# Tensor-product loop of a graph network: spread over 128 rows, and two pairs of VectorE operations merged

## The edit

The two arrays `sh_split` and `pick` get 128 rows instead of 8; the rows beyond 8 are zero, set once. The eight PSUM banks become one tensor, so that one VectorE operation reads two banks. `outer_spread` is one operation instead of two, and `lo` one instead of `lo(0)` and `lo(1)`; it stands where `lo(1)` stood. The counts of the semaphores follow. The stages of ScalarE and their order stay as they are.

```diff
-        bank = [ctx.enter_context(nc.psum_tensor(f"bank{k}", [P, 512], F32)) for k in range(8)]
+        banks = ctx.enter_context(nc.psum_tensor("banks", [P, 8, 512], F32))
+        bank = [banks[:, k, :] for k in range(8)]
...
-            sh_split = [sb(f"sh_split{b}", [8, ST], F32R, ph) for b in range(2)]
-            pick = [sb(f"pick{c}", [8, P], F32R, ph) for c in range(2)]
+            sh_split = [sb(f"sh_split{b}", [P, ST], F32R, ph) for b in range(2)]
+            pick = [sb(f"pick{c}", [P, P], F32R, ph) for c in range(2)]
...
                     def outer_spread(it, i, b):
                         dve.wait_ge(x_out, i + 1)
                         dve.wait_ge(sh_mm, i + 1)
-                        need(dve, lo_out, i * 3 - 4)
-                        for c in range(2):
-                            dve.tensor_tensor(z[b % 2][:, 2 + c, :], bank[SH_BANK + c][:, :], xT[b % 2][:, :], ALU.mult)\
-                               .then_inc(z_ready, 1)
+                        need(dve, lo_out, i * 2 - 3)
+                        dve.tensor_tensor(z[b % 2][:, 2:4, :], banks[:, SH_BANK:SH_BANK + 2, :],
+                                          bcast(xT[b % 2][:, :], 1, 2), ALU.mult).then_inc(z_ready, 1)
...
-                    def lo(k):
-                        def stage(it, i, b):
-                            dve.wait_ge(hi_out, i * 3 + k + 1)
-                            need(dve, a_mm, i * 2 - 2)
-                            c = slice(2 * k, 2 * k + 2)
-                            dve.tensor_tensor(z_lo[b % 2][:, c, :], z[b % 2][:, c, :], z_hi[b % 2][:, c, :].bitcast(F32),
-                                              ALU.subtract).then_inc(lo_out, 1)
-                        return stage
+                    def lo(it, i, b):
+                        dve.wait_ge(hi_out, i * 3 + 2)
+                        need(dve, a_mm, i * 2 - 2)
+                        dve.tensor_tensor(z_lo[b % 2][:, :, :], z[b % 2][:, :, :], z_hi[b % 2][:, 0:4, :].bitcast(F32),
+                                          ALU.subtract).then_inc(lo_out, 1)
...
-                    pipelined(dve, [(product(1), -1), (subtract, -2), (outer_spread, 2), (logits, -1), (weigh, -2), (lo(0), 1),
-                                    (outer, 2), (lo(1), 1), (lo_last, 1), (outer_last, 3), (segment_max, -1),
+                    pipelined(dve, [(product(1), -1), (subtract, -2), (outer_spread, 2), (logits, -1), (weigh, -2),
+                                    (outer, 2), (lo, 1), (lo_last, 1), (outer_last, 3), (segment_max, -1),
                                     (product(0), 0)], RING)
```

More of the change, by code:

```diff
@@ L1294, in gnn @@
             sh = [sb(f"sh{b}", [P, 2, ST], F32, ph) for b in range(2)]
-            sh_split = [sb(f"sh_split{b}", [8, ST], F32R, ph) for b in range(2)]
-            pick = [sb(f"pick{c}", [8, P], F32R, ph) for c in range(2)]
+            sh_split = [sb(f"sh_split{b}", [P, ST], F32R, ph) for b in range(2)]
+            pick = [sb(f"pick{c}", [P, P], F32R, ph) for c in range(2)]
+            split_zero = sem("split_zero")
             sh_last = [sb(f"sh_last{b}", [P, ST // 2], F32, ph) for b in range(2)]
@@ L1355, in load_split @@
                         need(sp, sh_mm, i - 1)
-                        sp.dma_start(sh_split[b % 2][:, :].bitcast(F32), sh_split_tab[bass.ds(i, 1)].rearrange("a k e -> (a k) e"))\
+                        sp.dma_start(sh_split[b % 2][0:8, :].bitcast(F32), sh_split_tab[bass.ds(i, 1)].rearrange("a k e -> (a k) e"))\
                           .then_inc(split_in[b % 2], 16)
                     def load_sh(it, i, b):
-                        need(sp, z_ready, i * 3 - 3)
+                        need(sp, z_ready, i * 2 - 2)
                         for r, f in enumerate(rows_of):
@@ L1393, in store @@
                                      rows[b][:, :, :]).then_inc(rows_out[b], 16)
+                    sp.wait_ge(split_zero, 2)
                     pipelined(sp, [(load_split, 4), (load_sh_last, 4), (load_sh, 3), (load_drow, 2), (load_q, 2), (load_mask, 1), (store, -4), (load_w, 1)], RING)
@@ L1425, in spread_sh @@
                         pe.wait_ge(split_in[b % 2], 16 * (2 * it + b // 2 + 1))
-                        need(pe, z_ready, i * 3 - 1)
+                        need(pe, z_ready, i * 2 - 1)
                         for c in range(2):
@@ L1457, in stage @@
                         def stage(it, i, b):
-                            pe.wait_ge(lo_out, i * 3 + 3)
+                            pe.wait_ge(lo_out, i * 2 + 2)
                             need(pe, kv_ready, i * 2 + q // 2 - 1)
@@ L1503, in take_x @@
                         act.wait_ge(x_mm, i + 1)
-                        need(act, z_ready, i * 3 - 3)
+                        need(act, z_ready, i * 2 - 2)
                         for f in rows_of:
@@ L1513, in stage @@
                         def stage(it, i, b):
-                            act.wait_ge(z_ready, i * 3 + 3)
+                            act.wait_ge(z_ready, i * 2 + 2)
                             need(act, a_mm, i * 2 - 2)
@@ L1579, in _ @@
                 def _(dve):
+                    for b in range(2):
+                        dve.memset(sh_split[b][:, :].bitcast(F32), 0.0).then_inc(split_zero, 1)
                     dve.memset(one[:, :], 1.0).then_inc(max_zero, 1)
@@ L1582, in _ @@
                         dve.tensor_tensor(pick[c][:, :].rearrange("p (r i) -> p r i", r=2),
-                                          bcast(ident[0:8, 2 * c:2 * c + 2], 2, D), bcast(ident[0:8, 2 * c + 4:2 * c + 6], 2, D),
+                                          bcast(ident[:, 2 * c:2 * c + 2], 2, D), bcast(ident[:, 2 * c + 4:2 * c + 6], 2, D),
                                           ALU.add).then_inc(max_zero, 1)
@@ L1607, in outer_last @@
                         dve.wait_ge(sh_last_in[b % 2], 32 * (2 * it + b // 2 + 1))
-                        need(dve, lo_out, i * 3 - 3)
+                        need(dve, lo_out, i * 2 - 2)
                         dve.tensor_tensor(z_last[b % 2][:, :], bank[0][:, 0:2 * P], sh_last[b % 2][:, :], ALU.mult)\
                            .then_inc(z_last_ready, 1)
-                    def lo(k):
-                        def stage(it, i, b):
-                            dve.wait_ge(hi_out, i * 3 + k + 1)
-                            need(dve, a_mm, i * 2 - 2)
-                            c = slice(2 * k, 2 * k + 2)
-                            dve.tensor_tensor(z_lo[b % 2][:, c, :], z[b % 2][:, c, :], z_hi[b % 2][:, c, :].bitcast(F32),
-                                              ALU.subtract).then_inc(lo_out, 1)
-                        return stage
+                    def lo(it, i, b):
[3 more added lines that the diff above has]
+                                          ALU.subtract).then_inc(lo_out, 1)
                     def lo_last(it, i, b):
```

## The computation

```python
def tensor_product(x_e, sh, w, C):
    # x_e: [E,64], sh: [E,9], w: [E,O] weights of the edge, C: [64,9,O]
    acc = sh[:, 0:1] * (x_e @ C[:, 0, :])
    for s in range(1, 9):
        acc = acc + sh[:, s:s + 1] * (x_e @ C[:, s, :])
    return acc * w

k = tensor_product(x_dst, edge_sh, wk, Cqk).reshape(-1, H, DQK)
v = tensor_product(x_dst, edge_sh, wv, Cv).reshape(-1, H, DV)
attn = jnp.einsum('ehd,ehd->eh', q[edge_src], k)
amax = jax.ops.segment_max(attn, edge_src, num_segments=n)
ex = jnp.exp(attn - amax[edge_src])
```

## Baseline

| | before |
|---|---|
| median of 3 runs | 3509.51 us (3508.45 to 3511.28) |
| the profiled execution: time, span | 3508.79 us, 3507.0 us |
| busy in the span: TensorE, VectorE, ScalarE, GpSimd | 89%, 78%, 57%, 63% |
| busy in 100 us of this loop (2000 to 2100 us): TensorE, VectorE, ScalarE, GpSimd | 100.00, 96.67, 81.09, 63.60 us |
| granted TensorE clock in that stretch | 1.00 |
| mean of one VectorE operation that makes `z` from 128 x 512, of one that makes `z_lo` from 128 x 1024 | 686 ns, 1222 ns |

### Its profile

How to read it: one execution, slowest core, us unless ns; L and a number is a source line. 1 busy time by engine, 2 the same in 40 slices (tenths; PEclk the granted TensorE clock), 3 DMA queues, 4 the chain that set the end, 5 groups by cost and what they waited for, 6 DMA issues and landing times. The chain is left out here.

```text
span 3507.0 us, 84055 instructions
## 1 busy us (share of the span) xinstructions
PE 3115.3 (89%) x23119; PEld 2862.1 (82%) x23119; DVE 2746.5 (78%) x4894; ACT 1981.5 (57%) x4756; POOL 2199.4 (63%) x1999
## 2 busy tenths in 40 slices
PE   2199999999999822799999999999999999999963
PEld 1188888888888721699999999999999999999953
DVE  5366666666666613799999999999999999999953
ACT  1033333333333221688888888888888888888830
POOL 3577777777777643666666666666666666666530
PEclk8599999999999955899999999999999999999975
DMA  8599999999999851677777777777777777777731
GB/s 301 158 278 279 280 279 279 278 279 280 280 280 279 242 148 55 175 210 210 211 209 212 211 212 210 208 209 211 211 210 212 211 210 211 208 209 211 211 99 38
DMA packets 806632, 763.43 MB, mean 218 GB/s; under 512 B 399091, under 2 KB 667358, under 8 KB 805685
## 3 DMA queue, kind: packets, MB, share of 16 engines
q1 hardware_dynamic: 629902, 641.34, 60.3%
q0 software_dynamic: 56640, 87.65, 10.9%
q10 hardware_dynamic: 120030, 33.79, 4.4%
HBM read 471.62 MB, written 291.76 MB: 218 GB/s over the span
## 5 line engine op out<-in xcount | busy, mean ns | idle before, releaser
L1405 POOL DMA_INDIRECT xg<-h_tab,src_i x808 | 965.6, 1195 | 222.1 <-issue 191.7
L806 POOL DMA_INDIRECT kv<-kv_tab,src_i x808 | 800.3, 991 | 246.1 <-issue 245.5
L1465 PE MATMUL bank<-C_hi,z_hi 128*128 128x256 f32 x4040 | 657.2, 293 | 0.0
L1465 PE MATMUL bank<-C_lo,z_hi 128*128 128x256 f32 x4040 | 603.9, 279 | 0.0
L1415 POOL TENSOR_TENSOR kq<-kvs,q_of 128x512 f32<-128x512 f32 x202 | 258.8, 1281 | 529.0 <-DVE kvs L1641 529.0
L1465 PEld LDWEIGHTS bank<-C_lo,z_hi 128*128 128x128 f32 x4040 | 530.5, 188 | 0.0
L1465 PEld LDWEIGHTS bank<-C_hi,z_hi 128*128 128x128 f32 x4040 | 529.3, 189 | 0.8
L1620 DVE TENSOR_TENSOR z_lo<-z,z_hi 128x1024 fp32r<-128x1024 f32 x404 | 493.5, 1222 | 25.2 <-ACT z_hi L1517 7.9
L930 DVE TENSOR_TENSOR wsb<-bank,b 128x512 f32<-128x512 f32 x404 | 279.5, 692 | 297.6 <-PE bank L994 297.5
L1465 PE MATMUL bank<-C_hi,z_lo 128*128 128x256 f32 x3232 | 509.8, 279 | 0.0
L1517 ACT ACTIVATE z_hi<-z 128x1024 fp32r<-128x1024 f32 x404 | 426.7, 1056 | 138.3 <-PE bank L1465 138.1
(11 more groups left out here) (257 smaller groups left out, 5169.6 us busy)
## 6 DMA issues: line engine op xcount, KB each, us to landing
w_tab<-wsb SPq DMA_DIRECT2D x202, 512.0 KB, 3.4
sh<-sh_tab SPq DMA_DIRECT2D x404, 256.0 KB
win<-w_tab SPq DMA_DIRECT2D x202, 512.0 KB, 4.7
sum_edge<-rowt SPq DMA_DIRECT2D x202, 288.0 KB, 3.9
q_edge<-zq SPq DMA_DIRECT2D x202, 256.0 KB
qs<-q_edge SPq DMA_DIRECT2D x202, 256.0 KB, 3.9
sum_edge<-rows ACTq DMA_DIRECT2D x202, 136.0 KB
qs<-q_edge SPq DMA_DIRECT2D x202, 128.0 KB
```

The costliest lines, as they stand in the source:

```text
L806: pool.indirect_dma_start(kv[b][:, q, :], None, kv0_tab, bass.IndirectOffsetOnAxis(ap=src_i[:, i * Q + q:i * Q + q + 1], axis=0))\
L1405: pool.indirect_dma_start(xg[b][:, q, :], None, h1_tab, bass.IndirectOffsetOnAxis(ap=src_i[:, i * Q + q:i * Q + q + 1], axis=0))\
L1465: ins = nc.tensor.matmul(bank[6 + q // 2][:, (q % 2) * 2 * O1:(q % 2 + 1) * 2 * O1], zt[b % 2][:, c, e], ct[:, c, :], start=(n == 0), stop ...
```

## Expected

TensorE bounds the kernel before at 9.62 us a step; after the change a ring of waits does, at 10.08. The extra 0.46 us over about 200 steps gives 92 us, less a few: 3597 us, between 3560 and 3625.

## Timing with the edit

| | before | changed |
|---|---|---|
| median (lowest to highest) | 3508.98 us (3507.91 to 3511.28), 4 runs | 3578.22 us (3577.71 to 3579.83), 4 runs |
| the profiled execution's span | 3507.0 us | 3576.1 us |
| one step of the loop, from two starts of the spread | 9.625 us | 9.947 us |
| busy in 203.4 us (2000 to 2203.4 us): TensorE, VectorE, ScalarE, GpSimd | 203.40, 196.29, 164.92, 128.32 us | 198.13, 186.31, 159.43, 155.34 us |

What follows compares the result with a forecast made beforehand.

Steps and rivals of the forecast that it cites:

- TensorE sets the pace of the kernel before: In the loop before the change, TensorE is never idle and sets the pace, 9.62 us a step.
- A saving on VectorE is worth nothing by itself: In the loop, VectorE is busy 96.67 of 100 us, so saving an operation there alone gains nothing.
- lo(0) moves behind `hi(1)`, into a ring of VectorE, the subtraction, ScalarE and `hi(1)`: In the loop, merging puts lo(0), which ran ahead of outer, into a ring of waits with 9.01 us of work.
- 2048 elements take 2.29 us, 1.07 more than lo(1): Merged low part on VectorE: about 2.29 us, scaled from 686 ns for 512 elements and 1222 ns for 1024.
- The ring has 10.08 us of work: After the merge, the ring's work of about 10.08 us a step exceeds TensorE's 9.62 and becomes the pace.
- the 9.01 us of work before the merge: The ring's work before the change: one turn of 9.84 us without 0.65 and 0.18 us waiting for TensorE.
- the sum: Whole kernel: 0.46 us times 202 steps less the pipeline's ends, about 200, makes it 92 us slower, less a few.
- The merged outer_spread isn't in the ring, the wider spread doesn't matter any more: Outside the ring: merged outer_spread saves perhaps 0.07 us on VectorE; 128 rows may shorten the spread's 0.73 us on TensorE.
- The way to the other side: Slack ring, TensorE still the pace, spread 0.2 us shorter: 40 us saved, 3470 us; faster by over 0.2% had chance 0.08.

## Looking back

### Why the prediction was right, and where a size was off

The main cause of the measured 69 us is the merged low part. It must wait for both roundings of `z`, and the second, `hi(1)`, stands late in ScalarE's step. That closes a ring of waits: VectorE gets to its subtraction (`below`) only after the low part, ScalarE's `copy_max` and then `hi(1)` only after the subtraction, and the next low part only after `hi(1)`. Merged alone into the kernel before, it took the time from 3510.15 to 3580.66 us; taken out of the changed kernel, 3470.22 us; kept in it with `hi(1)` moved right behind `hi(0)`, 3456.61 us, the idle time of VectorE ahead of it gone from 112.8 to 0.3 us.

- "TensorE sets the pace of the kernel before": right. With the spread over 128 rows alone, a saving on TensorE only, the kernel took 3471.11 us against 3510.15. VectorE was close behind: with that saving the step stopped at 9.404 us, which is VectorE's own (last point of this section).
- "A saving on VectorE is worth nothing by itself": not shown, as no run made one alone in the kernel before. The kernel with the wide spread and merged `outer_spread` (3470.22 us) and the one with the wide spread alone (3471.11 us) are 0.9 us apart, inside their noise, but TensorE is not the pace in either: there VectorE's saving went into a longer wait for GpSimd's product (last point of this section).
- "lo(0) moves behind `hi(1)`, into a ring of VectorE, the subtraction, ScalarE and `hi(1)`": right, and shown by the three kernels named above.
- "2048 elements take 2.29 us, 1.07 more than lo(1)": the profile has 2293 ns against 1222 ns, as forecast. The Trainium skill ("Perfetto Trace Analysis", Optimizing Scalar/DVE Operations) says that grouping can help where the engine is saturated, and that breaking up instructions can let work finish sooner where an engine that isn't saturated causes bubbles in others. The runs agree with both halves, each in its place. After the merge VectorE was busy 186.31 of 203.40 us and TensorE had to wait, and taking the low part in two again saved 108 us. With `hi(1)` moved forward VectorE was busy 196.52 us, and the kernel with the merged low part was the faster one (3456.61 against 3470.22 us).
- "The ring has 10.08 us of work": too much; a step took 9.947 us. The term that was mis-sized is the 9.01 us of work before the merge, read from one turn of 9.84 us less 0.65 and 0.18 us of waiting for TensorE. The mean is 8.87. In that turn the subtraction began 1.42 us after the two products began; after the change, where the transposition that it needs is never late, it began 1.18 us after them. So 0.24 us of it was waiting, and the profile lists 0.18. In most steps of before it lists none there, and the distance is still 1.32 us. These are the rows, before and then after (timeline, VectorE):

```profile
2507.57 1.25 DVE L1641 TENSOR_TENSOR kvs<-win,bank 128x512 f32<-128x512 f32 x2
2508.99 0.19 DVE L1669 TENSOR_TENSOR below<-attn,bank 128x32 f32<-128x32 f32 x1 [0.18 <-PE bank L1484]
...
2517.20 1.25 DVE L1641 TENSOR_TENSOR kvs<-win,bank 128x512 f32<-128x512 f32 x2
2518.52 0.19 DVE L1669 TENSOR_TENSOR below<-attn,bank 128x32 f32<-128x32 f32 x1
```

```profile
2526.20 1.25 DVE L1641 TENSOR_TENSOR kvs<-win,banks 128x512 f32<-128x512 f32 x2
2527.38 0.17 DVE L1669 TENSOR_TENSOR below<-attn,banks 128x32 f32<-128x32 f32 x1
```

  The waits of before (1500 to 3300 us: total, times, longest), for ScalarE ahead of `take_q` and for VectorE ahead of the subtraction:

```profile
ACT q_of L1549 <- PE bank L1452: 109.5, 187, 0.7
...
DVE below L1669 <- PE bank L1484: 8.2, 46, 0.2
```

  With 0.24 us in the 46 steps that list a wait and 0.14 in the other 141, the mean wait ahead of the subtraction is 0.16 us; ahead of `take_q` it is 0.59. The mean step of 9.625 us less both has 8.87 us of work in the ring, and with 1.07 more it is 9.94, against 9.947 measured. Of the 0.14 us that was too much, 0.06 was the waiting that the profile doesn't list, and 0.08 came from one turn taken for the mean. With 9.94 in the place of 10.08 the sum gives 0.32 us times 202, 65 us, where the prediction had 92 (less a few: 3597 us). The time, 3578.22 us, lies in the range of 3560 to 3625.
- "The merged outer_spread isn't in the ring, the wider spread doesn't matter any more": right while the ring sets the pace. The wider spread saves 39 us where TensorE sets it, and in the changed kernel none of that is seen: the merged low part costs 70.5 us alone and the whole change 69 us, which is the same within the noise.
- The way to the other side, a faster kernel at 3470 us by the spread: the spread alone gave 3471.11 us, so it was a true gain, and it would have shown if the ring had been slack. That the number fits is partly luck. TensorE's stretch around the spread got 0.28 us shorter (1.22 to 0.94), not 0.2, and VectorE let only 0.22 of it through.
- What the prediction doesn't have is how close VectorE is behind TensorE. In the kernels with the wide spread and the low parts in two, TensorE reads as busy for 203.40 of 203.4 us, and yet VectorE sets the pace. The only wait of VectorE that the profile lists in them is for GpSimd's product ahead of `logits`, and GpSimd's product waits in turn for VectorE's own two products. Here is that wait with the low parts in two and all the rest of the change, and then with everything merged and `hi(1)` forward (1500 to 3300 us; with the wide spread alone it is 9.4 us in 47 waits):

```profile
DVE attn L1654 <- POOL kq L1418: 38.4, 192, 0.3
```

```profile
DVE attn L1650 <- POOL kq L1418: 38.8, 193, 0.3
```

  The last two kernels differ by 14 us, and VectorE accounts for it: from the start of its first low part (or of `outer`, where the low part is merged) to that of `lo_last`, with `outer` in both, it needs 3.52 and 3.45 us, and its other distances between starts are the same in both to 0.01 us in the mean. These are the rows, low parts in two and then merged:

```profile
2499.86 1.22 DVE L1624 TENSOR_TENSOR z_lo<-z,z_hi 128x1024 fp32r<-128x1024 f32 x1
...
2503.38 0.85 DVE L1634 TENSOR_TENSOR z_hi<-z_last,z_hi 64x256 fp32r<-64x256 f32 x2
```

```profile
2502.11 1.22 DVE L1598 TENSOR_TENSOR z<-xT,sh 128x1024 f32<-128x1024 f32 x1
...
2505.56 0.85 DVE L1630 TENSOR_TENSOR z_hi<-z_last,z_hi 64x256 fp32r<-64x256 f32 x2
```

  0.07 us a step, times 202, is 14 us, and the step went from 9.41 to 9.34 us. So once the ring is slack, the merge is worth what it saves on VectorE. This is read from the traces; no run took more work off VectorE alone to try it.

What stays open: what `hi(1)` forward does by itself, with the low parts in two, and what the merged `outer_spread` does by itself; neither was run.

### What to carry to other kernels

A merged operation waits for the last of all its inputs and gives its result at once. So before two operations are made one, look where the later input is made in the other engine's order, and follow the ring that closes through it: where the engines are full to 97%, half a microsecond of new waiting in a step (here 112.8 us in 202 steps) costs more than the fixed time of an operation saves. If the input can be moved into idle time of its engine, as `hi(1)` could into 1.3 us that ScalarE waited, the merge costs nothing and its saving counts (14 us here). And a wait that this profile lists can be too short, or not be listed at all: compare the distance of starts with that in a step where the other side isn't late. For the same reason an engine that reads as 100% busy need not be the one that sets the pace.

### What the runs showed of the hardware that was not expected

- A spread of 8 rows cost TensorE more than one of 128 rows, in a stream of multiplies with 128 rows: 1.22 us against 0.94 us for the stretch from the multiplies ahead of it to the transposition behind it, and 39 us in the whole kernel. The two weight loads take nearly the same time (medians of 182 and 188 ns), which agrees with the Trainium skill ("TensorE: Matmul & The Clock Gate", LDWEIGHTS), by which the number of rows doesn't set the time of a load. What changes is when loads begin. Timeline of the weight loads before, and then of the kernel with the wide spread alone:

```profile
2506.98 0.54 PEld L1465 LDWEIGHTS bank<-C_hi,z_lo 128*128 128x128 f32 x4
2507.66 0.29 PEld L1429 LDWEIGHTS bank<-sh_split,pick 8*128 8x128 f32 x2
...
2508.32 0.20 PEld L1441 LDWEIGHTS bank<-ident,xg 128*128 128x128 f32 x2 [0.37 <-issue]
```

```profile
2505.31 0.53 PEld L1467 LDWEIGHTS bank<-C_hi,z_lo 128*128 128x128 f32 x4
2505.78 0.31 PEld L1431 LDWEIGHTS bank<-sh_split,pick 128*128 128x128 f32 x2
...
2506.13 0.38 PEld L1443 LDWEIGHTS bank<-ident,xg 128*128 128x128 f32 x2
```

  With 8 rows the spread's first load began 0.14 us after the loads ahead of it had ended, with 128 rows 0.06 us before that. The same on the way back: the transposition's first load, with 128 rows again, began 0.66 us after the spread's with 8 rows, and 0.35 us after it with 128. What in TensorE holds them back is not shown.
- GpSimd's gathers went from 1195 to 1556 ns in the mean, and to 1424 ns with the wide spread alone, whose time was 39 us shorter, so their length did not set the pace. In one turn of the changed kernel the gather that began at 2502.51, during the merged low part, took 2.47 us and ended 0.83 us after it; the one that began at 2510.25, during `outer`, took 1.93 us and ended 0.82 us after that; the other two took 0.94 and 0.99 us. The Trainium skill ("SBUF — State Buffer", Who interferes with whom) says that a VectorE operation on two tensors with both inputs in SBUF contends with GpSimd's reads. The trace agrees so far as these four gathers go.
